# Experts stage of a convolution-attention-experts kernel: first-layer products three units ahead of the second layer, activations in rings of four

## The edit

The constant AHEAD goes from 2 to 3. The first-layer products of a unit are issued three units before its second-layer product in place of two, VectorE's gated step and its split move with them, and the rings `a_f`, `a_hi` and `a_lo` grow from three buffers to four. The amount of work is the same.

```diff
 UPC = NE * FT
-AHEAD = 2
+AHEAD = 3
 A_RING = AHEAD + 1
```

## The computation

```python
def _L1_ffn_ref(x, Wg, W1, W2, W3, b3):     # x: (2, 2304, 128), 8 experts, F = 384
    logits = jnp.einsum('bsd,de->bse', x, Wg)
    top_logits, top_idx = jax.lax.top_k(logits, TOP_K)
    top_w = jax.nn.softmax(top_logits, axis=-1)
    onehot = jax.nn.one_hot(top_idx, NUM_EXPERTS, dtype=x.dtype)
    C = jnp.sum(onehot * top_w[..., None], axis=-2)
    h = jnp.einsum('bsd,edf->bsef', x, W1)
    g = jnp.einsum('bsd,edf->bsef', x, W3) + b3
    act = jax.nn.silu(h) * g
    out = jnp.einsum('bse,bsef,efd->bsd', C, act, W2)
    return out
...
t = t + _L1_ffn_ref(_ln_t(t), ...)
```

## The kernel as it stood

| | before |
|---|---|
| median of 3 executions | 3094.04 us (3086.75 to 3094.15) |
| profiled execution: time, span | 3087.17 us, 3085.0 us |
| TensorE (PE) matmul busy | 2742.2 us (89%) |
| TensorE weight load (PEld) busy | 1849.2 us (60%) |
| VectorE (DVE) busy | 2009.1 us (65%) |
| ScalarE (ACT) busy | 1448.3 us (47%) |
| GpSimd (POOL) busy | 277.9 us (9%) |

### One profiled run, no edit

How to read it: one execution, slowest core, us unless ns; L and a number is a source line. 1 busy time by engine, 2 the same in 40 slices (tenths; PEclk the granted TensorE clock), 3 DMA queues, 4 the chain that set the end, 5 groups by cost and what they waited for, 6 DMA issues and landing times. The chain is left out here.

```text
span 3085.0 us, 51909 instructions
## 1 busy us (share of the span) xinstructions
PE 2742.2 (89%) x16268; PEld 1849.2 (60%) x16268; DVE 2009.1 (65%) x3845; ACT 1448.3 (47%) x2349; POOL 277.9 (9%) x330
## 2 busy tenths in 40 slices
PE   6878778689999998999999998999999969999999
PEld 5768667445555555555545554555545458888888
DVE  4453351467676776767767766667767567777777
ACT  2353451435444444444444444444445445555555
POOL 1001010300000000000000000000000011111111
PEclk9889878779999999999999999999999958999999
DMA  3431421500000000000000000000000000000000
GB/s 125 86 52 47 77 40 25 204 11 3 12 13 7 9 13 4 11 13 6 11 11 12 5 12 12 4 12 9 7 9 1 1 1 4 6 3 5 5 5 6
DMA packets 111682, 69.15 MB, mean 22 GB/s; under 512 B 79928, under 2 KB 106360, under 8 KB 110496
## 3 DMA queue, kind: packets, MB, share of 16 engines
q1 hardware_dynamic: 108896, 55.30, 7.9%
q0 software_dynamic: 2304, 10.77, 2.2%
q10 hardware_dynamic: 288, 0.48, 0.0%
HBM read 45.16 MB, written 22.10 MB: 22 GB/s over the span
## 5 line engine op out<-in xcount | busy, mean ns | idle before, releaser
L1454 ACT ACTIVATE a_p<-a_s,a_bias_s 128x768 f32<-128x768 f32 (+1 forms) x912 | 744.0, 864 | 721.7 <-PE a_s L1338 476.7
L1523 DVE TENSOR_REDUCE a_tm<-a_m 128x6 f32<-128x768 f32 x864 | 826.9, 957 | 234.5 <-PE a_m L1322 220.9
L1348 PE MATMUL a_o<-a_p,a_v 128*64 128x384 f32 x3456 | 667.2, 503 | 0.3 <-ACT a_p L1454 0.3
L1322 PE MATMUL a_m<-a_k_hl,a_q_hh 64*128 64x384 f32 x1728 | 349.1, 401 | 126.9 <-DVE a_tm L1523 109.9
L1333 PE MATMUL a_s<-a_q_hh,a_k_hl 128*128 128x384 f32 x1728 | 414.9, 357 | 10.9 <-issue 9.7
L1322 PEld LDWEIGHTS a_m<-a_k_hl,a_q_hh 64*128 64x128 f32 x1728 | 164.6, 187 | 405.7 <-DVE a_tm L1523 394.8
L1348 PEld LDWEIGHTS a_o<-a_p,a_v 128*64 128x64 f32 x3456 | 206.1, 136 | 253.9 <-issue 242.5
L1333 PEld LDWEIGHTS a_s<-a_q_hh,a_k_hl 128*128 128x128 f32 x1728 | 291.1, 189 | 75.3 <-issue 61.2
L1338 PE MATMUL a_s<-a_q_lm,a_k_hl 64*128 64x384 f32 x1728 | 282.1, 395 | 0.0
L1303 POOL TENSOR_TENSOR tok<-tok,a_ho 128x384 f32<-128x384 f32 x96 | 96.4, 1004 | 1791.9 <-DVE a_ho L1560 1791.9
L1833 DVE SCALAR_TENSOR_TENSOR e_wf<-e_g_ps,e_b,e_wf 128x384 f32<-128x384 f32 x288 | 178.0, 618 | 113.2 <-ACT e_wf L1793 85.2
(11 more groups left out here) (234 smaller groups left out, 4023.7 us busy)
## 6 DMA issues: line engine op xcount, KB each, us to landing
n_k<-qk_store SPq DMA_DIRECT2D x36, 192.0 KB, 5.6
n_q<-qk_store POOLq DMA_DIRECT2D x36, 192.0 KB, 9.1
v_store<-v_sb SPq DMA_DIRECT2D x6, 1152.0 KB, 5.1
a_v<-v_store SPq DMA_DIRECT2D x16, 432.0 KB, 4.5
e_wf<-w SPq DMA_DIRECT2D x3, 1536.0 KB, 9.8
a_q_lm<-max_store SPq DMA_DIRECT2D x192, 1.5 KB
t<-x SPq DMA_DIRECT2D x2, 1152.0 KB, 7.1
qk_store<-c_k_hi SPq DMA_DIRECT2D x12, 192.0 KB, 1.9
```

The source lines that it names most:

```text
L1322: mm = pe.matmul(m_ps[:, k, 0:BAND], q_hh[b][rows(k), tile(qt)], every_other(k_hl[b], k, group), start=True, stop=True)
L1348: mm = pe.matmul(o_ps[k * HALF:(k + 1) * HALF, 0, 0:BAND], vh[a][:, 2 * j + k, :], probs[:, 2 * ring(a, g) + k, :], start=(j == 0), stop=( ...
L1454: ins = act.activation(probs[:, 2 * ring(a, g) + first:2 * ring(a, g) + last, :], s_ps[:, 2 * (g % 2) + first:2 * (g % 2) + last, 0:BAND], ...
L1523: dve.tensor_reduce(to, m_ps[:, :, 0:BAND].rearrange("p b (t x) -> p b t x", x=TILE), AX.X, ALU.max).then_inc(s["max_read"], 1)
```

## Expected

The prediction took TensorE in the experts stage, at full clock, to set the pace. Removing its stall of 0.55 us for each of 96 experts gave 3094 - 53 = 3041 us, range 3033 to 3056 us.

## Measured

New time over old: 0.9835, so faster.

| | before | after |
|---|---|---|
| median | 3092.63 us (3086.75 to 3094.15, 4 executions) | 3040.12 us (3035.51 to 3046.92, 4 executions) |
| ratio after / before | | 0.9835, 95% interval 0.9812 to 0.9859 |
| profiled execution: time, span | 3087.17 us, 3085.0 us | 3041.60 us, 3039.4 us |

A forecast was written before the change was run, and what follows sets the result against it.

The forecast's parts named there:

- The main cause: Experts stage: TensorE's second-layer product of one unit waits for VectorE's split, 96 times, 54.6 us; one more unit covers it.
- the split needn't become faster: Late split stays 1.16 us beside GpSimd's add; nine more matmuls, about 1.6 us, exceed its 0.63 us lateness.
- VectorE could follow: Experts stage: VectorE idles up to 1.1 us per expert waiting for silu, 85.2 us in all, above the 53 us saved.
- The other outcome that the prediction named: Stall only moves to the first layer, g buffers freed late; expert stays 5.49 us, 3094 us; no change had chance 0.05.
- The size of the stall: Experts stage: TensorE's stall costs 0.55 us for each of 96 experts, 53 us, all coming off the program's end.
- the 3094 us from which it was worked out: Whole kernel's starting time, from which the 53 us saving was subtracted to give 3041 us.
- Why the split came late: Experts stage, VectorE: the late split is the one that takes 1.16 us while GpSimd adds, coming 0.63 us late.
- a little might stay behind at the chunk edges: At the experts stage's twelve chunk edges a little of the saving may stay behind; no size given.

## Afterwards

### Why the prediction was right, and which term was too large

**The main cause: right, and shown.** The prediction said that the second-layer product of one unit of each expert waits for the split on VectorE (the subtraction that makes the low part of an activation), and that one more unit between first and second layer would cover that. The wait of TensorE for the split went from 54.6 us to 0.8 us, and the kernel from 3092.63 to 3040.12 us. With the lead (the units by which the first layer runs ahead of the second) raised alone and the rings left at three buffers the kernel took 3040.64 us (ratio 0.984); with the lead raised on TensorE alone, 3044.11 us (0.9853); with the rings deepened alone, 3086.98 us (0.9995); with VectorE's order changed alone, 3091.80 us (1.0008). So what made the kernel faster are the nine more matmuls that TensorE has to do between a unit's first layer and its second-layer product; the fourth buffer is idle weight.

The Trainium skill, page "Perfetto Trace Analysis", section "Optimization Strategy", says that a gap which repeats steadily on the engine that should be busy can mean too few buffers for the next tile. By the run with deeper rings for the activations alone, which kept 54.9 us of waits, that wasn't so here: the gap came from the order of issue.

**That the split needn't become faster: right.** After the change the split that overlaps GpSimd's add still takes 1.19 us; it ends 0.99 us ahead of the product that needs it.

**That VectorE could follow: right.** It was predicted from its idle time, 85.2 us of waiting for silu against 53 us to be saved. That wait fell by 42.9 us to 42.3 us, and TensorE had 0.8 us left to wait for the split. The other outcome that the prediction named, that the stall would only move to the first layer because the two g buffers come free late, shows nowhere: the trace after has no wait of a first-layer matmul for a buffer.

**The size of the stall: too large by 4 us.** The prediction took 0.55 us for all 96 experts, 53 us. The trace gives 48.9 us from the first expert to the last. The 0.55 us was read in the middle of the stage, where the chunks run in a loop, and there it was right (5.49 us an expert before, 4.92 after, so 0.57). But the first and the last chunk, 16 experts of the 96, are written out and not looped, and there the stall was small. GpSimd's adds and the splits of the first chunk in the kernel before (start us, duration us, engine, line, instruction, idle before and its releaser):

```profile
2577.13 1.02 POOL L1878 TENSOR_TENSOR t<-t,e_wf 128x384 f32<-128x384 f32 x1 [4.09 <-DVE e_wf L1847]
...
2582.24 1.02 POOL L1878 TENSOR_TENSOR t<-t,e_wf 128x384 f32<-128x384 f32 x1 [4.09 <-DVE e_wf L1847]
```

```profile
2576.50 0.55 DVE L1847 TENSOR_TENSOR e_wf<-e_z_ps,e_wf 128x384 f32<-128x384 f32 x1
...
2577.08 0.62 DVE L1833 SCALAR_TENSOR_TENSOR e_wf<-e_g_ps,e_b,e_wf 128x384 f32<-128x384 f32 x1
...
2577.62 0.95 DVE L1839 TENSOR_TENSOR e_alo<-e_wf,e_ahi 128x384 fp32r<-128x384 f32 x1
```

An expert takes 5.11 us there (2577.13 to 2582.24) and about as long in the last chunk, 0.19 us over the 4.92 us after, and the slow split takes only 0.95 us. The sum is then 80 x 0.57 + 16 x 0.19 = 48.6 us, close to the 48.9 us of the trace. The sum of waits, 54.6 us, seemed to confirm the 53 us, but those are waits of weight loads, which without a stall start ahead of their matmul (one at 2803.52 us for a matmul at 2803.69): a wait of 0.62 us cost 0.57 us. The medians differ by 52.5 us, with an interval of 44 to 58 us, so they don't tell 49 from 53; beside 19 further executions of the kernel before, with a median of 3088.74 us, the lead with rings of three saved 48.1 us. That 3041 us came within 1 us of the measured 3040.12 us is in part luck: the 3094 us from which it was worked out lies 5 us above that median, and 53 us lies 4 us above what the stage gave, so that the two nearly cancel.

**Why the split came late: right for the unit that stalled, but not all that a lead of two costs.** The prediction named the split that runs while GpSimd adds. With that add limited to 16 of 384 tokens, which leaves out most of the sum, no split took over 0.559 us, and the second unit of an expert, which had waited 95 times, waited once. The kernel with a lead of two then took 3056.28 us beside 3093.05 us, 36.8 us less; by the traces, 34.6 us from the first expert to the last, of the 48.9 us that the change gave. The rest went to another stall, which the prediction didn't see: in the looped chunks the third unit now waited about 0.19 us, 17.0 us in all, with VectorE idle for want of silu ahead of it. VectorE runs a unit's split behind the next unit's gated step, which needs the next unit's silu, and with a lead of two that chain ends too late in the loop by itself. The longer lead covers both stalls.

**That a little might stay behind at the chunk edges: not so.** The two waits, 0.8 us together, are all that is left; both stand in the last chunk, and the longest is 0.5 us.

### What to carry to other kernels

Where several engines pass a unit round and the busiest of them waits at the same point in every round, compare the length of the chain with the work that the busy engine has between the two ends; one more unit of lead is cheap when the other engines have idle time and no buffer has to grow, and the engine that is late doesn't have to be made faster. Count into the chain what stands ahead of the awaited step in its engine's order. When one late step is taken out, look for the next: the wait may have moved to another unit. Read the stall in each form of the loop (first, looped and last passes) before it is multiplied, and take its cost from the distance between rounds, not from the sum of a weight load's waits. Raise the lead and the buffers separately: here the buffers weren't needed.

### What the runs showed of the hardware

The same split of 128 x 384 values took 0.55 us by itself and 1.16 us when GpSimd's add had begun 0.27 us ahead of it (add from 2800.51 to 2801.52, split from 2800.78 to 2801.94); in the first chunk, with the add 0.49 us ahead, it took 0.95 us. Both times it ended 0.42 us after the add's end. The gated step, which reads one of its two tensors from PSUM, took 0.62 us beside the add (2577.08) as without it. The Trainium skill, page "SBUF — State Buffer", section "Who interferes with whom", states that a VectorE instruction with two SBUF inputs contends with a GpSimd instruction that reads SBUF, that one with at most one SBUF input doesn't (outside of two-port modes), that the shared pair of ports is an exclusive lock, and that the order of issue decides who blocks. The trace agrees: the split reads both inputs from SBUF, starts after the add, and its end follows the add's end. But the 0.42 us behind the add are less than the 0.55 us that the split takes by itself, so it wasn't held for the whole of its work.

In the loop the contention was worse. In the first chunk, which is written out, GpSimd's add began 0.63 us after the weighing step began (2576.50 to 2577.13), in the looped chunks 0.84 us after (2799.67 to 2800.51), and in the last chunk, written out again, 0.63 us after; VectorE's gated step followed at 0.58 us each time. The add reached deeper into the split, which took 0.21 us longer. Why the add starts later in the loop was not tried.
